# A pre-LN attention and ternary-FFN block: work moved between engines, fewer DMAs, and new orders

## The chip, the cores and the metric

One core of one Trainium2 chip. The metric is the device time of one execution in microseconds; before the change it is 169.34 us (median of 3 runs, 168.92 to 169.75). PE is TensorE, DVE VectorE, ACT ScalarE, POOL GpSimd, SP the engine that issues all DMAs here.

## What is computed

Four batches of 512 tokens, width 256, 16 heads of 16, FFN width 1024, all float32:

```python
y = layernorm(x)
Q, K, V = relu(y @ Wq.T + bq), relu(y @ Wk.T + bk), y @ Wv.T + bv
Q, K = Q * decay, K * decay                  # decay = exp(-pos / n)
KV, Ksum = einsum('bhnd,bhne->bhde', K, V), K.sum(over tokens)
out = einsum('bhnd,bhde->bhne', Q, KV) / (einsum('bhnd,bhd->bhn', Q, Ksum) + 1e-6)
x = x + out @ Wo.T + bo
y2 = layernorm(x)
wu, wg, wd = ternary(W_up), ternary(W_gate), ternary(W_down)   # sign pattern times mean(|W|)
x = x + (silu(y2 @ wu.T) * (y2 @ wg.T)) @ wd.T
```

## The kernel before

The program is written engine by engine: one list of calls for each of PE, DVE, ACT, POOL and SP, each call a small function with its own semaphore waits. Each engine takes its list strictly in order, so the order of the calls, written out by hand, is the schedule. A function's arguments are a part `j` (half of the 512 tokens), a chunk `e` (one of 8 chunks of 128 of the FFN width) and the batch `b`.

Precision is kept by splitting operands: a "hi" part (rounded by ACT's copy, functions `high_of_...`) and a "lo" part (the difference, `low_of_...` on POOL or DVE). A product is then hi by hi, hi by lo and lo by hi. So between two products of PE there is nearly always an ACT copy and a POOL or DVE subtraction.

Head of the program (batch 0): `mean_of_weight` (PE) and `centre_weight` (DVE) take the mean out of Wk and Wq, `high_of_weight` (ACT) and `low_of_weight` split them (that of Wk on DVE, L838; that of Wq on POOL, L416); `turn_x0` (PE) transposes x. `project_k` and `project_q` run `project` (L1208): for each pair of token tile and chunk the hi by hi and the hi by lo product in turn, then the four lo by hi products; before the first one, PE waits for all of w_lo (L1227, L1235). Then `sum_k` (sum of k over the tokens, in PSUM), `copy_ksum` (ACT, to SBUF), `high_kx` and `low_kx` (k times x), `sum_kv`, `mask_kv` (DVE: kv_full, then kvT), `q_times_ksum`, `sum_q`, `find_z`, `normalise_q` (DVE), `turn_qz` (PE), `fold_wo`, `attend` (PE), `add_attention` (DVE). `sum_abs`, `sum_scale`, `find_scale`, `round_weight`, `sign_weight` make the ternary weights beside it, `scale_of_out` (DVE, L997) the product of their scales. `keep_warm` (L1431) issues products of zeros on PE, for no result.

Second half of a batch: `norm2_stats`, `norm2_var`, `rstd2_of` (POOL), `norm2`, `high_of_y2`, `low_of_y2` and then, for batches 1 to 3, DMA transposes on SP (L364 to L367): four per batch, one for each of hi and lo and each half of the tokens, each with its own semaphore. `up(e, b)` and `gate(e, b)` (L1361) wait at e = 0 for the two hi transposes, run two products, wait for the two lo ones and run two more. `silu_of_up` (ACT), `hidden` (DVE), `high_of_hidden`, `low_of_hidden` and `down` follow, chunk by chunk; work of batch b + 1's attention is threaded between the chunks of batch b. `finish` (DVE) adds the result, SP stores it: one store per batch, three for the last.

Loads are all issued at the start on SP, Wk first. Transposes and stores stand on SP's queue after them in order of batch.

## Time and profile before

| What | Value |
|---|---|
| median of 3 runs | 169.34 us (168.92 to 169.75) |
| the profiled execution, own time | 169.14 us |
| its span in the trace | 167.3 us (1.84 less) |
| PE busy | 157.5 us, 94% |
| DVE, POOL, ACT busy | 124.4 (74%), 100.0 (60%), 91.3 us (55%) |
| chain that ended last, by engine | PE 69%, POOL 11%, DVE 9%, ACT 5% |
| DMA | 12.24 MB, mean 73 GB/s |

Times in rows are from the start of the span. A busy PE includes the keep_warm products. A matmul's duration overlaps the next one's, so what one costs is the distance between starts. "Idle before <- releaser" tells how long the engine waited before an instruction and what it waited for.

### The profile page before, as it was taken

How to read it: one execution, taken by the hardware profiler on the slowest of the kernel's cores; microseconds unless marked ns; L12 is line 12 of the kernel's file. 1: busy time of each engine (PE TensorE's matmuls, PEld its weight loads, DVE VectorE, ACT ScalarE, POOL GpSimd, SP SyncE). 2: the span in 40 equal slices, each digit the busy share in tenths (PEclk: the TensorE clock that was granted, in tenths of full speed). 3: DMA queues.
4: the chain of work that ended last, by engine and by line, in shares of the span. 5: the costliest groups of instructions: out<-in, count | busy, mean ns of one | idle time of the engine just before them, and what ended most of it. 6: DMA issues, size and time to landing. Idle time of an engine off the chain costs nothing.

```text
span 167.3 us, 2808 instructions
## 1 busy us (share of the span) xinstructions
PE 157.5 (94%) x1016; PEld 113.7 (68%) x1016; DVE 124.4 (74%) x242; ACT 91.3 (55%) x156; POOL 100.0 (60%) x101
## 2 busy tenths in 40 slices
PE   6979999999897999999999999999999999999980
PEld 2678788968664697767756885768877566555670
DVE  0599898899999839889998687849788773453171
ACT  3329693699376643894566227543461662546430
POOL 2489569938969585389794964863083450534500
PEclk9999999999999999999999999999999999999998
DMA  5999960000000000230003000410003033030003
GB/s 149 340 421 419 411 268 2 2 4 0 0 2 0 2 4 0 56 70 4 0 2 125 4 0 0 95 35 0 0 0 125 4 63 63 2 125 4 0 0 127
DMA packets 9710, 12.24 MB, mean 73 GB/s; under 512 B 6880, under 2 KB 7136, under 8 KB 9312
## 3 DMA queue, kind: packets, MB, share of 16 engines
q1 hardware_dynamic: 9696, 12.06, 21.0%
q8 instruction: 8, 0.13, 0.3%
q14 instruction: 6, 0.05, 0.1%
HBM read 8.39 MB, written 2.10 MB: 63 GB/s over the span
## 4 chain that ended last, share of the span: by engine, by line
PE 69%; POOL 11%; DVE 9%; ACT 5%; issue 2%; DVEq 0%; POOLq 0%
PE down L1408 8%; PE down L1407 8%; PE gate L1370 7%; PE up L1370 7%; PE up L1375 7%; PE gate L1375 7%; POOL k_lo L430 3%; PE down L1433 2%; POOL rstd L405 2%; PE bank_a L1335 2%; DVE stats L809 2%; POOL rounded L444 1%; DVE rounded L994 1%; ACT qgT L650 1%; POOL decayed_b L390 1%
## 5 line engine op out<-in xcount | busy, mean ns | idle before, releaser
L462 POOL TENSOR_TENSOR hid_lo<-hid,hid_hi 128x512 f16<-128x512 f32 x27 | 32.4, 1203 | 32.8 <-ACT hid_hi L638 32.8
L630 ACT ACTIVATE silu<-up,up_scale 128x512 f32<-128x512 f32 x32 | 21.8, 685 | 21.2 <-PE up L1375 21.2
L960 DVE SCALAR_TENSOR_TENSOR hid<-silu,hid_scale,gate 128x512 f32<-128x512 f32 x31 | 22.9, 742 | 12.4 <-ACT silu L630 8.8
L1407 PE MATMUL down<-qdT,hid_hi 128*128 128x256 f16 x120 | 27.8, 273 | 0.0
L1408 PE MATMUL down<-qdT,hid_lo 128*128 128x256 f16 x120 | 27.7, 273 | 0.0
L638 ACT CAST hid_hi<-hid 128x512 f16<-128x512 f32 x31 | 19.1, 616 | 15.7 <-DVE hid L960 10.3
L1407 PEld LDWEIGHTS down<-qdT,hid_hi 128*128 128x128 f16 x120 | 11.7, 98 | 3.8 <-issue 0.3
L414 POOL TENSOR_TENSOR y_lo<-y,y_hi 128x512 fp32r<-128x512 f32 x8 | 12.7, 1596 | 2.7 <-ACT y_hi L560 2.7
L1408 PEld LDWEIGHTS down<-qdT,hid_lo 128*128 128x128 f16 x120 | 11.8, 98 | 3.6
L430 POOL TENSOR_TENSOR k_lo<-kq,k_hi 128x512 fp32r<-128x512 f32 x8 | 10.3, 1292 | 4.2 <-ACT kq L589 4.2
L809 DVE BATCH_NORM_STATS2 stats<-x_all 128x6 f32<-128x256 f32 x32 | 11.5, 414 | 0.2
L824 DVE TENSOR_SCALAR y<-x_all,mv,rstd 128x256 f32<-128x256 f32 x20 | 10.4, 565 | 0.5 <-POOL rstd L401 0.4
L405 POOL TENSOR_TENSOR rstd<-var,minus_half 128x4 f32<-128x4 f32 x4 | 6.3, 1565 | 6.4 <-DVE var L820 6.4
L1370 PE MATMUL up<-rounded,quT 128*128 128x512 f16 x32 | 9.6, 380 | 0.0
L1370 PE MATMUL gate<-rounded,qgT 128*128 128x512 f16 x32 | 9.5, 380 | 0.0
L1375 PE MATMUL up<-rounded,quT 128*128 128x512 f16 x32 | 9.5, 379 | 0.0
L1375 PE MATMUL gate<-rounded,qgT 128*128 128x512 f16 x32 | 9.5, 379 | 0.0
L425 POOL TENSOR_TENSOR xT_lo<-xT_raw,xT_hi 128x512 fp32r<-128x512 f32 x6 | 8.4, 1398 | 1.5 <-ACT xT_hi L579 1.5
L1370 PE MATMUL up<-y2T_even,quT 128*128 128x512 f16 x28 | 8.4, 380 | 0.6 <-DVE hid L960 0.6
L967 DVE TENSOR_TENSOR hid_lo<-hid,hid_hi 128x512 f16<-128x512 f32 x4 | 4.0, 1011 | 6.3 <-ACT hid_hi L638 6.3
L455 POOL TENSOR_TENSOR xb<-x_all,cst 128x512 f32<-128x512 f32 x8 | 8.8, 1094 | 0.0
L1370 PE MATMUL gate<-y2T_even,qgT 128*128 128x512 f16 x28 | 8.4, 380 | 0.3 <-DVE hid L960 0.3
(215 smaller groups left out, 410.6 us busy)
## 6 DMA issues: line engine op xcount, KB each, us to landing
xT_raw<-in_xT_dram SPq DMA_DIRECT2D x3, 512.0 KB, 13.9
x_all<-in_x_dram SPq DMA_DIRECT2D x3, 512.0 KB, 14.6
out_dram<-x_all SPq DMA_DIRECT2D x3, 512.0 KB, 2.6
wu_raw<-in_w_up_dram SPq DMA_DIRECT2D x1, 1024.0 KB, 7.2
...
x_all<-in_x_dram SPq DMA_DIRECT2D x2, 256.0 KB, 4.4
...
```

Source lines behind the costliest of these rows:

```text
L414: nc.gpsimd.tensor_tensor(y_lo[:, t], y[:, t], y_hi[:, t].bitcast(F32), ALU.subtract).then_inc(s_y_lo, 1)
L430: nc.gpsimd.tensor_tensor(k_lo[:, t], k[:, t], k_hi[:, t].bitcast(F32), ALU.subtract).then_inc(s_k_lo, 1)
L462: nc.gpsimd.tensor_tensor(hid_lo[:, i], hid[:, i], hid_hi[:, i], ALU.subtract).then_inc(s_hid_lo, 1)
L630: nc.scalar.activation(silu[:, e % 2], up_ps[e % 2][:], ACT.Silu, scale=up_scale[:]).then_inc(s_silu, 1)
L638: nc.scalar.copy(hid_hi[:, e % HID_BUFS], hid[:, e % HID_BUFS]).then_inc(s_hid_hi, 1)
L809: nc.vector.bn_stats(stats[:, t], rows(x_all, b)[:, t])
L824: last = nc.vector.tensor_scalar(dst[:, t], rows(x_all, b)[:, t], mv[:, t, 0:1], rstd[:, t:t + 1], ALU.subtract, ALU.mult)
L960: nc.vector.scalar_tensor_tensor(hid[:, e % HID_BUFS], silu[:, e % 2], hid_scale[:], gate_ps[e % 2][:], ALU.mult, ALU.mult).then_inc(s_hid, 1)
L1370: mm(out_, w[:, d, part(e, P)], turned(0, d, b), start=d == 0, stop=False)
L1375: last = mm(out_, w[:, d, part(e, P)], turned(1, d, b), start=False, stop=d == DH - 1)
L1407: mm(ps, hid_hi[:, e % HID_BUFS, tok], qdT[:, e], start=e == 0 and (own or t % 2 == 0), stop=False, skip_group_check=True)
L1408: return mm(ps, hid_lo[:, e % HID_BUFS, tok], qdT[:, e], start=False, stop=e == E - 1, skip_group_check=True)
```

## The change

- `low_of_weight(0)` moves from DVE to POOL. `project` runs in three steps: all hi by hi, then all hi by lo, then all lo by hi; the wait for w_lo moves from before the first product to before the second step (batch 0).
- On PE the mean of Wk comes before the eight first keep_warm products; the other warm products are spread anew (26 in all, 28 before).
- `q_times_ksum(0)` reads ksum from PSUM and waits for `sum_k` alone; `copy_ksum(0)` then waits for it.
- Two DMA transposes per batch, one of hi and one of lo, each of twice the size, with one semaphore each; the last batch's result goes out in two stores, not three.
- `scale_of_out` moves from DVE to ACT, as three instructions; `finish(., 0)` waits for it.
- All five orders are new. POOL's `rstd_and_shift(2)` and `(3)` get waits, since the variances come earlier.

```diff
         @block.sync
-                    for j in range(2):
-                        sp.wait_ge(ready, b * 2 + j + 1)
-                        sp.dma_start_transpose(y2T[(b + 1) % 2][n][:, part(j, T)], y2_part[n][:, part(j, SEQ)]).then_inc(y2T_in[n][j], 16)
+                    sp.wait_ge(ready, b * 2 + 2)
+                    sp.dma_start_transpose(y2T[(b + 1) % 2][n], y2_part[n]).then_inc(y2T_in[n], 16)
...
-            for n, t in enumerate((slice(0, 2), slice(2, 3), slice(3, 4))):
-                sp.wait_ge(s_out, LAST * 2 + n + 1)
...
+            for j in range(2):
+                sp.wait_ge(s_out, LAST * 2 + (1, 3)[j])
...
         @block.gpsimd
                 pool.wait_ge(s_var1, b + 1)
+                if b == 2:
+                    pool.wait_ge(s_k, 4)
+                    pool.wait_ge(s_q, 4)
+                if b == 3:
+                    pool.wait_ge(s_kq, T)
...
             decay_biases(0)
+            low_of_weight(0)
...
             low_of_weight(1)
-            low_of_y(0, 0)
             low_of_k(0, 0)
             low_of_k(1, 0)
+            low_of_y(0, 0)
             low_of_y(1, 0)
...
         @block.scalar
                 act.wait_ge(s_ksumps, b + 1)
+                if b == 0:
+                    act.wait_ge(s_q_ksum, 1)
...
+            def scale_of_out():
+                act.wait_ge(inv_done, 3)
+                nc.scalar.mul(ug_scale[:], scale[:, 0:1], scale[:, 1:2]).then_inc(s_ug_scale, 1)
+                act.wait_ge(s_ug_scale, 1)
+                nc.scalar.mul(ugd_scale[:], ug_scale[:], scale[:, 2:3]).then_inc(s_ug_scale, 1)
+                act.wait_ge(s_ug_scale, 2)
+                nc.scalar.mul(out_scale[:], ugd_scale[:], 1.0 / HID_SCALE).then_inc(s_out_scale, 1)
...
-            sum_abs(2, wd_raw)
             high_of_qz(0, 0)
             high_of_qz(1, 0)
+            sum_abs(2, wd_raw)
...
         @block.vector
-                dve.wait_ge(s_ksum, b + 1)
-                nc.vector.scalar_tensor_tensor(q_ksum[:], q, 0.0, ksum[:].unsqueeze(1).broadcast_to([P, T, D]),
+                if b:
+                    dve.wait_ge(s_ksum, b + 1)
+                else:
+                    dve.wait_ge(s_ksumps, 1)
+                at = ksum[:] if b else ksum_ps[0][:, D:2 * D]
+                nc.vector.scalar_tensor_tensor(q_ksum[:], q, 0.0, at.unsqueeze(1).broadcast_to([P, T, D]),
...
             hidden(2, 0)
+            mask_kv(1)
             round_weight(2, wd_raw)
+            low_of_qz(0, 1)
             hidden(3, 0)
-            mask_kv(1)
-            low_of_qz(0, 1)
...
         @block.tensor
                 pe.wait_ge(s_xT_hi, 2 * b + 2 if b else j + 1)
+                if b == 0:
+                    pe.wait_ge(s_w_hi, n + 1)
                 for ps, tok, i in pairs:
                     for d in range(DH):
                         mm(ps, xT_hi[:, d, tok], w_hi[:, d, c], start=i == 0 and d == 0, stop=False, skip_group_check=True)
+                if b == 0:
+                    pe.wait_ge(s_w_lo[n], 1)
+                for ps, tok, i in pairs:
+                    for d in range(DH):
                         mm(ps, xT_hi[:, d, tok], w_lo[:, d, c], start=False, stop=False, skip_group_check=True)
...
-            project_k(0, 1)
-            sum_kv(0)
-            sum_scale(1)
-            project_k(1, 1)
+            sum_scale(1)
+            keep_warm(2, down_ps[1])
+            sum_kv(0)
             turn_qz(0, 0)
             turn_qz(1, 0)
+            project_k(0, 1)
             fold_wo(0)
...
+            attend(0, 1)
+            attend(1, 1)
             down(0, 0)
             down(1, 0)
             project_kq(0, 2)
             project_kq(1, 2)
+            down(2, 0)
             project_kq(2, 2)
             project_kq(3, 2)
+            gate(6, 0)
+            up(6, 0)
+            up(7, 0)
             gate(7, 0)
+            down(3, 0)
+            high_kx(0, 2)
             up(0, 1)
```

**Order 1: PE at the start of the program**, before (gate0 and gate1 are PSUM banks that hold the weights' means, bank_a and bank_b the transposes of x, up0 the first half of k):

```order
L1433 MATMUL down1<-warm 128x512 x8
L1197 MATMUL gate0<-wk_raw,mean_of 128x256 x2
L1205 MATMUL bank_a<-cst,x_all 128x128 x4
L1205 MATMUL bank_b<-cst,x_all 128x128 x4
L1197 MATMUL gate1<-wq_raw,mean_of 128x256 x2
L1216 MATMUL up0<-w_hi,xT_hi 128x256
L1217 MATMUL up0<-w_lo,xT_hi 128x256
```

and in the change:

```order
L1208 MATMUL gate0<-wk_raw,mean_of 128x256 x2
L1444 MATMUL down1<-warm 128x512 x8
L1216 MATMUL bank_a<-cst,x_all 128x128 x4
L1216 MATMUL bank_b<-cst,x_all 128x128 x4
L1208 MATMUL gate1<-wq_raw,mean_of 128x256 x2
L1229 MATMUL up0<-w_hi,xT_hi 128x256 x4
L1234 MATMUL up0<-w_lo,xT_hi 128x256 x4
L1238 MATMUL up0<-w_hi,xT_lo 128x256 x4
L1229 MATMUL up1<-w_hi,xT_hi 128x256 x4
```

The mean of Wk has moved ahead of the eight warm products, and the products of w_hi and w_lo, which took turns, stand in groups of four.

**Order 2: DVE in batch 0, from the bias of q on**, before (gate0 and gate1 hold q, up0 and up1 the sums behind the weights' scales, down0 ksum; stats1, mv1, minus_mean1 are the first norm of batch 1):

```order
L866 SCALAR_TENSOR_TENSOR kq<-gate0,decayed_rstd1,decayed_b 128x256 x2
L866 SCALAR_TENSOR_TENSOR kq<-gate1,decayed_rstd1,decayed_b 128x256 x2
L988 TENSOR_SCALAR scale<-up1 128x1
L990 RECIPROCAL inv_scale<-scale 128x1
L881 SCALAR_TENSOR_TENSOR q_ksum<-kq,ksum 128x1024
L886 TENSOR_REDUCE q_sum<-q_ksum 128x64
L809 BN_STATS stats1<-x_all 128x6 x4
L890 TENSOR_SCALAR den<-q_sum 128x64
L892 RECIPROCAL z<-den 128x64
L815 BN_AGGR mv1<-stats1 128x2 x4
L819 TENSOR_SCALAR minus_mean1<-mv1 128x4
L820 TENSOR_SCALAR var1<-mv1 128x4
```

and in the change:

```order
L877 SCALAR_TENSOR_TENSOR kq<-gate0,decayed_rstd1,decayed_b 128x256 x2
L877 SCALAR_TENSOR_TENSOR kq<-gate1,decayed_rstd1,decayed_b 128x256 x2
L896 SCALAR_TENSOR_TENSOR q_ksum<-kq,down0 128x1024
L901 TENSOR_REDUCE q_sum<-q_ksum 128x64
L1005 TENSOR_SCALAR scale<-up1 128x1
L1007 RECIPROCAL inv_scale<-scale 128x1
L905 TENSOR_SCALAR den<-q_sum 128x64
L907 RECIPROCAL z<-den 128x64
L911 SCALAR_TENSOR_TENSOR qz<-kq,z 128x1024
L827 BN_STATS stats1<-x_all 128x6 x2
L1005 TENSOR_SCALAR scale<-up0 128x1
L1007 RECIPROCAL inv_scale<-scale 128x1
```

q_ksum reads PSUM, and stands ahead of the first scale; the chain to qz now runs without batch 1's stats and variance between its steps, which come behind it.

**Order 3: SP's transposes and first stores**, before (y2_hi_done and y2_lo_done count the halves of the hi and the lo part; sizes are partitions by tiles by 128):

```order
L367 DMA_TRANSPOSE rounded<-rounded 128x4x128 [waits y2_hi_done] x2
L367 DMA_TRANSPOSE rounded<-rounded 128x4x128 [waits y2_lo_done] x2
L369 DMA out_dram<-x_all 128x1024 [waits out_done]
L367 DMA_TRANSPOSE y2T_even<-rounded 128x4x128 [waits y2_hi_done] x2
L367 DMA_TRANSPOSE y2T_even<-rounded 128x4x128 [waits y2_lo_done] x2
```

and in the change:

```order
L368 DMA_TRANSPOSE rounded<-rounded 128x8x128 [waits y2_hi_done]
L368 DMA_TRANSPOSE rounded<-rounded 128x8x128 [waits y2_lo_done]
L370 DMA out_dram<-x_all 128x1024 [waits out_done]
L368 DMA_TRANSPOSE y2T_even<-rounded 128x8x128 [waits y2_hi_done]
L368 DMA_TRANSPOSE y2T_even<-rounded 128x8x128 [waits y2_lo_done]
```

Each pair of transposes has become one of twice the size, which waits for both halves.

## Rows read from the trace of the kernel before

**Rows 1.** The page, part 1: busy us, share of the span and instructions of each engine.

```profile
PE 157.5 (94%) x1016; PEld 113.7 (68%) x1016; DVE 124.4 (74%) x242; ACT 91.3 (55%) x156; POOL 100.0 (60%) x101
```

**Rows 2.** Stretches: length; busy us of PE, PEld, DVE, ACT, POOL; granted clock; DMA.

```profile
0.00:4.79 4.79, 3.39 (x8) 1.37 (x9) 0.00 (x0) 1.49 (x2) 1.80 (x13) 1.00 0.58 148
29.52:43.17 13.65, 12.87 (x99) 10.83 (x100) 12.65 (x33) 11.84 (x20) 10.30 (x10) 1.00 0.01 2
43.17:61.70 18.53, 17.65 (x113) 12.71 (x113) 15.22 (x27) 10.91 (x18) 14.90 (x13) 1.00 0.01 2
74.25:111.54 37.29, 36.89 (x231) 26.45 (x229) 29.55 (x50) 19.20 (x36) 29.72 (x26) 1.00 0.11 29
```

**Rows 3.** Timeline of PE, later: start us, us, instruction, [idle before <-releaser].

```profile
29.52 0.36 PE L1348 MATMUL bank_b<-m_hi,qz_hi 128*128 128x256 f32 x1
...
43.17 0.36 PE L1291 MATMUL bank_b<-k_hi,y_hi 128*128 128x256 f32 x1 [0.43 <-POOL k_lo L430]
...
70.23 0.40 PE L1251 MATMUL bank_b<-w_hi,xT_hi 128*128 128x512 f32 x1
...
71.63 0.28 PE L1407 MATMUL down<-qdT,hid_hi 128*128 128x256 f16 x1
...
72.52 0.59 PE L1370 MATMUL gate<-y2T_even,qgT 128*128 128x512 f16 x2
...
73.38 0.27 PE L1407 MATMUL down<-qdT,hid_hi 128*128 128x256 f16 x1
```

**Rows 4.** Timeline of PE, first 10 us.

```profile
1.40 3.59 PE L1433 MATMUL down<-warm 128*128 128x512 f16 x8 [1.40 <-POOL warm L382]
4.79 1.31 PE L1197 MATMUL gate<-wk_raw,mean_of 128*128 128x256 f32 x4
6.03 0.63 PE L1205 MATMUL bank_a<-cst,x_all 128*128 128x128 f32 x4
...
9.45 0.39 PE L1216 MATMUL up<-w_hi,xT_hi 128*128 128x256 f32 x1 [1.03 <-DVE w_lo L842]
```

**Rows 5.** DMA issues: size, median us from issue to landing.

```profile
wk_raw<-in_wk_dram SPq DMA_DIRECT2D x1, 256.0 KB, 2.7
...
out_dram<-x_all SPq DMA_DIRECT2D x1, 256.0 KB, 2.0
out_dram<-x_all SPq DMA_DIRECT2D x2, 128.0 KB, 2.6
```

**Rows 6.** Timeline of POOL, batch 0.

```profile
13.65 1.29 POOL L414 TENSOR_TENSOR y_lo<-y,y_hi 128x512 fp32r<-128x512 f32 x1
14.89 2.64 POOL L430 TENSOR_TENSOR k_lo<-kq,k_hi 128x512 fp32r<-128x512 f32 x2
19.34 1.90 POOL L414 TENSOR_TENSOR y_lo<-y,y_hi 128x512 fp32r<-128x512 f32 x1 [1.80 <-ACT y_hi L560]
```

**Rows 7.** Timeline of DVE, batches 0 and 1.

```profile
18.85 1.22 DVE L881 SCALAR_TENSOR_TENSOR q_ksum<-kq,ksum 128x1024 f32<-128x1024 f32 x1
...
22.56 1.22 DVE L890 TENSOR_SCALAR den<-q_sum 128x64 f32<-128x64 f32 x1
...
27.04 0.42 DVE L910 TENSOR_TENSOR kvT<-kv_full,cst 128x256 f32<-128x256 f32 x1
...
46.42 1.10 DVE L998 TENSOR_TENSOR ug_scale<-scale 128x1 f32<-128x1 f32 x1
...
47.80 0.19 DVE L890 TENSOR_SCALAR den<-q_sum 128x64 f32<-128x64 f32 x1
...
51.07 2.04 DVE L994 TENSOR_SCALAR rounded<-wd_raw,inv_scale 128x2048 f32<-128x2048 f32 x1
```

**Rows 8.** SP: line L367 (ns min/median/max) and a plain load's issue.

```profile
L367 SPq DMA_TRANSPOSE rounded<-rounded x8: 1198/1264/1267, 68.1 to 138.1; - x8
...
DMA to landing us min/median/max: 2.4/2.5/2.5
...
3.53 0.43 SPq L353 DMA_DIRECT2D wu_raw<-in_w_up_dram  x1
```

More of the change, by code:

```diff
@@ L1051, in _ @@
             low_of_y2T(1)
+            find_scale(2)
+            norm1_var(2)
             bias_q(1, 1)
-            find_scale(2)
-            norm1_stats(1, 2)
             hidden(0, 0)
-            hidden(1, 0)
             q_times_ksum(1)
             sum_q(1)
-            scale_of_out()
+            hidden(1, 0)
             find_z(1)
             normalise_q(1)
-            norm1_stats(0, 2)
             hidden(2, 0)
+            mask_kv(1)
             round_weight(2, wd_raw)
+            low_of_qz(0, 1)
@@ L1080, in _ @@
+            bias_kq(1, 2)
             norm2(0, 1)
             norm2(1, 1)
-            bias_kq(1, 2)
             low_of_y2(0, 1)
+            hidden(5, 0)
+            bias_kq(2, 2)
+            bias_kq(3, 2)
             low_of_y2(1, 1)
-            bias_kq(2, 2)
             hidden(6, 0)
-            bias_kq(3, 2)
-            norm1_stats(1, 3)
+            norm1_var(3)
             hidden(7, 0)
-            low_of_hidden(0)
-            norm1_var(3)
             q_times_ksum(2)
-            hidden(0, 1)
@@ L1111, in _ @@
-            bias_kq(0, 3)
+            hidden(1, 1)
+            add_attention(0, 2)
+            hidden(2, 1)
+            add_attention(1, 2)
+            finish(0, 0)
+            norm2_stats(0, 2)
+            bias_kq(0, 3)
+            norm2_stats(1, 2)
+            finish(1, 0)
+            bias_kq(1, 3)
+            bias_kq(2, 3)
+            norm2_var(2)
+            hidden(3, 1)
+            bias_kq(3, 3)
             hidden(4, 1)
             norm2(0, 2)
-            bias_kq(1, 3)
+            hidden(5, 1)
@@ L1366, in up_or_gate @@
                 if b and e == 0:
-                    for j in range(2):
-                        pe.wait_ge(y2T_in[0][j], 16 * b)
+                    pe.wait_ge(y2T_in[0], 16 * b)
                 for d in range(DH):
@@ L1371, in up_or_gate @@
                 if b and e == 0:
-                    for j in range(2):
-                        pe.wait_ge(y2T_in[1][j], 16 * b)
+                    pe.wait_ge(y2T_in[1], 16 * b)
                 for d in range(DH):
@@ L1444, in _ @@
             project_k(1, 0)
-            keep_warm(WARM_PRODUCTS[1])
+            keep_warm(3, down_ps[1])
             project_q(0, 0)
@@ L1449, in _ @@
             sum_k(0)
+            high_kx(0, 0)
             sum_scale(0)
-            keep_warm(4, up_ps[0])
-            high_kx(0, 0)
+            keep_warm(WARM_PRODUCTS[1])
             high_kx(1, 0)
@@ L1542, in _ @@
             project_kq(2, 3)
+            gate(4, 1)
+            project_kq(3, 3)
+            down(0, 1)
+            down(1, 1)
+            up(5, 1)
+            gate(5, 1)
             up(6, 1)
-            project_kq(3, 3)
-            gate(5, 1)
             gate(6, 1)
+            high_kx(0, 3)
             down(2, 1)
+            sum_k(3)
+            low_kx(0, 3)
+            up(7, 1)
+            high_kx(1, 3)
+            down(3, 1)
+            low_kx(1, 3)
             gate(7, 1)
-            down(3, 1)
             down(4, 1)
-            up(7, 1)
-            high_kx(0, 3)
-            low_kx(0, 3)
-            sum_k(3)
+            sum_kv(3)
+            down(5, 1)
+            gate(0, 2)
             up(0, 2)
-            gate(0, 2)
-            high_kx(1, 3)
-            low_kx(1, 3)
-            down(5, 1)
+            turn_qz(0, 3)
+            turn_qz(1, 3)
             gate(1, 2)
+            up(1, 2)
+            fold_wo(3)
             down(6, 1)
-            sum_kv(3)
-            turn_qz(0, 3)
-            up(1, 2)
+            up(2, 2)
             down(7, 1)
-            turn_qz(1, 3)
-            fold_wo(3)
-            up(2, 2)
+            up(3, 2)
             gate(2, 2)
             attend(0, 3)
+            gate(3, 2)
             attend(1, 3)
-            gate(3, 2)
-            up(3, 2)
+            up(4, 2)
             down(0, 2)
             down(1, 2)
+            up(5, 2)
             gate(4, 2)
-            up(4, 2)
-            up(5, 2)
+            down(2, 2)
             gate(5, 2)
-            down(2, 2)
             up(6, 2)
+            gate(6, 2)
             down(3, 2)
-            gate(6, 2)
+            up(7, 2)
             gate(7, 2)
```

379 lines of the change are left out of this document (176 added, 203 removed).

## The prediction

> **What bounds the kernel.** I read the page's busy times first: PE works 157.5 of 167.3 us [rows 1]. The stretches then say where that share is real. From 43.17 us on PE has almost no gap: it idles 0.88 us in 43.17 to 61.70 and 0.40 us in 74.25 to 111.54 [rows 2], and the other stretches behind 43 us hold no gap. Before 43 us PE is filled up with keep_warm products, which compute nothing; there the chain of waits runs over POOL, DVE and ACT. So the time is: the moment at which PE is free to run through (now 43.17, when it starts high_kx(0,1) [rows 3]), plus fixed work of PE, plus every later gap, plus the tail of the last stores. The change removes no real product (26 warm ones for 28). It can only gain by a shorter chain ahead of 43 us or by smaller gaps, and lose by a new gap.
>
> **The sum is made against the profiled execution**: span 167.3, its own time 169.14, 0.20 below the median of the three runs (169.34). I walk the new orders by hand: each instruction starts when its engine has finished the one ahead and its inputs are there, with durations from the rows.
>
> **The start of PE (order 1).** Now the eight warm products run from 1.40 at 0.43 us each, which for 512 columns is 1.2 GHz (the granted-clock column reads 1.00 all the same [rows 2]); the mean of Wk at 4.79 is the first to run faster [rows 4], while a product of 512 columns later takes 0.215 (four of a gate in 0.86 [rows 3]). In the change the mean comes first. Wk lands 2.7 us after its issue at 0.72 [rows 5], so PE starts at 3.45, not 1.40: four passes at 0.43 end at 5.2, and the eight warm ones stand in front of the transposes of x. If the clock again rises 3.8 us after the first product, at 7.3, they end at 7.9; if it doesn't, at 8.7. The transposes, which now start at 6.03 when x lands, so start 1.9 to 2.6 us later. Little of it is lost: project_k(0,0), now at 9.45 behind DVE's w_lo [rows 4], starts its first step without w_lo and can run at 9.7. I take +0.25. w_lo of Wk takes on POOL what y_lo takes there (1.29 [rows 6]) and ends near 8.2, ahead of PE and of the variance that POOL waits for next: hidden.
>
> **The k and q chain (order 2).** POOL does y_lo (1.29) before the two k_lo (2.64, ending at 17.53) [rows 6]; now after them. The second k_lo then waits for its relu at 15.65, not for POOL, and ends at 16.95: -0.6. q_times_ksum(0) starts at 18.85 [rows 7], behind sum_k, ACT's copy of ksum and find_scale(0); the copy and find_scale leave its path (0.4 each, partly beside each other), so it starts at about 17.7: -1.15. That copy itself waits in the new order for q_times_ksum, to 19.0. Queued behind it on ACT is sum_abs(1), at 19.3 (20.2 now, as two xT copies stand ahead of it); high_kx(1,0), which needs ksum, comes at 20.6. Hidden. Next, between q_sum and qz stand four stats and the variance of batch 1, and the den waits 1.0 us for POOL (1.22, but 0.19 where POOL is idle [rows 7]). In the new order the stats and the variance come behind qz, and POOL has nothing ready when den runs. qz is ready at 22.65. PE then isn't ready before 24.0, and mask_kv, now behind norm1_var(1), ends at 26.55: attend(0,0), now at 29.52 [rows 3], starts at 28.3: -1.2. PE has done the same real work by then, but for project_k(1,1), which follows.
>
> **29.5 to 43.2.** The same residual, stats, rstd2, norm2, turn_y2 chain, with two norm1_stats inserted and bias_q(1,1) moved behind. I get turn_y2(1) at 37.25 and high_kx(0,1) at 41.8: there the last k_lo no longer holds PE (0.43 now [rows 3]). **Lead 1.35 us.** PE idles 0.78 in this stretch now [rows 2], and fills 7 more warm products into it.
>
> **43 to 62.** scale_of_out leaves DVE (1.10 + 0.21 just before find_z(1) [rows 7]); on ACT it is three small instructions and two waits, some 0.8, at about 90 us where only finish(0,0) needs it: nothing. But low_of_qz(0,1), for which fold_wo(1) waits, now stands behind round_weight(2) (2.04 [rows 7]). I find PE waiting 0.45 at turn_qz(0,1) and 0.9 at fold_wo(1), 1.35 for 0.88 now: -0.47. Lead 0.9. The 0.40 at 88 us (turn_qz(1,2) behind mask_kv) goes, as the mask is done 0.6 us before PE gets there: **lead 1.3.** From 62 on I found every other input ready. POOL's three new waits are met when it arrives.
>
> **The transposes (order 3)** are the unknown. Each of the four per batch holds SP 1.20 to 1.27 us and lands 2.5 us after its issue [rows 8], so all four need 6.3 from the first. Two of double size: at the low end the issue costs the same 1.26, as plain DMAs' does (0.43 for 1024 KB [rows 8]), and only the data takes longer: the low half lands 3.8 us after the first issue (two issues, and the 1.24 from an issue's end to its landing) to 5.0 (that last part doubled), 4.4 in the middle. At the high end it doubles: 2.52 each, 6.3. In between, if 0.43 is fixed and the rest grows: 2.1 each, 5.45. What is needed: after attend(1,1) PE has four project_kq of 1.40, eight gates, ups and downs of 0.87, high_kx (0.95) and half of up(0,1) (0.43) before its low products: 14.0 us [rows 3]. The first transpose can be issued only when both halves of y2_hi are there (now when one is); ACT's second one stands behind high_of_hidden(5,0), and I get 9.5 us after attend(1,1). So a landing within 4.5 us costs nothing. After attend(1,3) it is 13.45 against 8.8, so 4.65; for batch 2 there is over 5. I take the low end, because no row here shows an issue that grows with the bytes: 0.
>
> **The tail.** Two last stores for three: the 256 KB one landed in 2.0, the 128 KB ones in 2.6 [rows 5], but the bytes and the last finish are the same. 0 to -0.5; I take -0.15, as the stores move their data back to back.
>
> **Sum:** 1.35 - 0.47 + 0.40 + 0.15 = 1.43 us; 169.14 - 1.43 = **167.7 us**. My own steps are worth 0.8 either way.
>
> **Rivals.** (a) **The transposes' issue grows with their size.** For it: a transpose of 128 KB holds SP 1.26, a plain DMA of eight times that 0.43 [rows 8], so something in it does grow. At 2.1 each PE waits 0.95 at up(0,1) and 0.8 at up(0,3): 169.4, no change. At 2.52: 1.8, 1.65 and 0.6 at gate(0,2), 4.05 together: 171.7, **slower**. It turns from gain to loss at about 2.0 each, and to over 0.5% slower at 2.2. The Trainium skill ("DMA: Bandwidth & Descriptors", section "Why a DMA increments its semaphore by 16 and not by 1") lists a transpose inside SBUF, for the generations before the newest, as one push per tile, 262,144 cycles for 8,192 tiles; by that rule this rival is what happens, and no run here shows two sizes yet.
>
> (b) **The head's lead is lost.** POOL's y_lo at 19.34 took 1.90, not 1.29, beside DVE's q_ksum of two SBUF operands [rows 6, 7]; the same can strike mask_kv's second step, kvT, of two SBUF operands (0.42 [rows 7]), which in the new order falls into POOL's rstd(1): up to +0.8. If also the clock rises late, +0.7: 169.2, no change. The Trainium skill ("SBUF — State Buffer", section "Who interferes with whom") says that a DVE instruction with two SBUF inputs and a GpSimd instruction that reads SBUF lock each other out for a whole instruction. By that rule q_times_ksum(0), with one operand in PSUM, no longer disturbs POOL, and kvT is delayed; the 1.90 agrees.
>
> (c) **More is gained**: the waits of 1.35 in 43 to 62 don't come: 166.4.
>
> **Numbers.** Forecast 0.47, (a) 0.28, half of it at each price, (b) 0.17, (c) 0.08. A measurement of this kernel can tell about 0.5% (0.85 us) from no change. Faster: nearly all of the forecast and (c), 0.52. Same: the half of (a) at 2.1, most of (b), little of the forecast, 0.28. Slower: the other half of (a) and tails, 0.20. The forecast alone would span 166.9 to 168.5. The range, 166.4 to 170.2, takes in (b), (c) and (a) up to an issue of about 2.25, and leaves 0.05 below and 0.13 above.
>
> **What would show it.** Right: q_times_ksum(0) near 17.7, attend(0,0) near 28.3, high_kx(0,1) near 41.8, transposes holding SP 1.3 each, PE without a gap over 0.3 us after 62. Wrong: transposes of 2 us and PE idle ahead of the low products of up(0,1) and up(0,3); kvT of 1 us; x's transposes after 8.7.

## The result and the profile after

The changed kernel takes **165.14 us** (median of 4 runs, 164.86 to 165.80) against 169.29 for the kernel before (4 runs): ratio 0.9752, 95% interval 0.9723 to 0.978. It is faster, as forecast, but by 4.15 us where 1.64 were forecast (167.7), and it lies below the range (166.4 to 170.2).

The profiled execution of the changed kernel is its slowest: 165.80 with a span of 164.0, while the other three have spans of 163.1 to 163.4. Against the profiled execution of before (169.14, span 167.3) it gains 3.3. The other 0.81 up to 4.15 are the distances of the two profiled executions from their medians (0.66 above, 0.15 below).

First the page's busy times (part 1) and four stretches of the trace (columns as in [rows 2]; the last one runs from high_kx(0,1) to the last product):

```profile
PE 156.1 (95%) x1014; PEld 114.8 (70%) x1014; DVE 116.3 (71%) x239; ACT 92.0 (56%) x159; POOL 96.9 (59%) x102
```

```profile
28.83:41.96 13.13, 13.02 (x108) 11.95 (x108) 11.43 (x36) 11.10 (x18) 10.73 (x10) 1.00 0.00 1
41.96:57.62 15.66, 15.66 (x104) 11.53 (x101) 13.61 (x23) 12.39 (x22) 12.57 (x12) 1.00 0.01 2
84.00:111.36 27.36, 26.92 (x172) 20.01 (x170) 21.32 (x35) 12.94 (x26) 19.49 (x17) 1.00 0.15 40
41.96:160.37 118.41, 117.97 (x755) 82.93 (x752) 83.76 (x151) 64.37 (x116) 65.42 (x59) 1.00 0.11 28
```

PE is now busy for 13.02 of the 13.13 us ahead of high_kx(0,1), warm products included, with no gap at all in 41.96 to 57.62, and one of 0.44 in 84.00 to 111.36. The same last row of the kernel before:

```profile
43.17:162.71 119.54, 118.26 (x752) 82.62 (x752) 88.91 (x158) 62.98 (x111) 69.52 (x60) 1.00 0.10 27
```

There 118.26 us of PE's time were busy behind high_kx(0,1), here 117.97. PE's timeline (columns as in [rows 3]) shows the moments that the forecast named:

```profile
3.49 2.04 PE L1208 MATMUL gate<-wk_raw,mean_of 128*128 128x256 f32 x4 [3.49 <-DMA wk_raw<-in_wk_dram]
...
5.33 3.62 PE L1444 MATMUL down<-warm 128*128 128x512 f16 x8
...
8.74 0.92 PE L1216 MATMUL bank_a<-cst,x_all 128*128 128x128 f32 x4
...
10.62 0.82 PE L1229 MATMUL up<-w_hi,xT_hi 128*128 128x256 f32 x4
...
28.83 0.36 PE L1361 MATMUL bank_b<-m_hi,qz_hi 128*128 128x256 f32 x1
...
41.96 0.36 PE L1304 MATMUL bank_b<-k_hi,y_hi 128*128 128x256 f32 x1
...
102.70 0.35 PE L1304 MATMUL bank_b<-k_hi,y_hi 128*128 128x256 f32 x1 [0.44 <-POOL k_lo L436]
```

| term | forecast | from the two traces |
|---|---|---|
| high_kx(0,1) starts earlier | 1.35 | 43.17 - 41.96 = 1.21 |
| waits of PE in the stretch behind it | -0.47 | 0.88 before, none now: +0.88 |
| the wait of 0.40 at 88 us | +0.40 | gone: +0.40 |
| a new wait at high_kx(0,3), 102.70 | 0 | -0.44 |
| PE busy behind high_kx(0,1) | 0 | 118.26 - 117.97 = +0.29 |
| from the start of the last product (162.44, now 160.10) to the end | 0.15 | 4.86 - 3.90 = +0.96 |
| sum | 1.43 | 3.30 |

So the lead and the 88 us came out near the forecast (the lead in part by luck, see point 3 of the section on why), PE has no long wait for a transpose, and two terms are wrong by over half a microsecond: the waits behind high_kx(0,1) (1.35 off) and the tail (0.8 off). Two smaller ones were not foreseen, -0.44 and +0.29; where the 0.29 of busy time comes from is open.

**The waits behind high_kx(0,1).** DVE in the changed kernel, then POOL in it, then POOL, DVE and PE in the kernel before (timelines):

```profile
18.54 1.22 DVE L896 SCALAR_TENSOR_TENSOR q_ksum<-kq,down 128x1024 f32<-128x1024 f32 x1 [0.19 <-PE down L1287]
...
26.23 0.43 DVE L925 TENSOR_TENSOR kvT<-kv_full,cst 128x256 f32<-128x256 f32 x1
...
43.05 1.21 DVE L896 SCALAR_TENSOR_TENSOR q_ksum<-kq,ksum 128x1024 f32<-128x1024 f32 x1
...
50.06 1.28 DVE L1011 TENSOR_SCALAR rounded<-wd_raw,inv_scale 128x2048 f32<-128x2048 f32 x1
```

```profile
25.77 1.02 POOL L411 TENSOR_TENSOR rstd<-var,minus_half 128x4 f32<-128x4 f32 x1 [0.18 <-DVE var L838]
...
41.83 1.30 POOL L420 TENSOR_TENSOR y_lo<-y,y_hi 128x512 fp32r<-128x512 f32 x1 [0.23 <-ACT y_hi L567]
...
43.09 2.05 POOL L411 TENSOR_TENSOR rstd<-var,minus_half 128x4 f32<-128x4 f32 x1
```

```profile
42.87 3.51 POOL L414 TENSOR_TENSOR y_lo<-y,y_hi 128x512 fp32r<-128x512 f32 x2
...
46.34 1.16 POOL L462 TENSOR_TENSOR hid_lo<-hid,hid_hi 128x512 f16<-128x512 f32 x1
...
50.94 1.08 POOL L455 TENSOR_TENSOR xb<-x_all,cst 128x512 f32<-128x512 f32 x1
```

```profile
43.33 1.92 DVE L881 SCALAR_TENSOR_TENSOR q_ksum<-kq,ksum 128x1024 f32<-128x1024 f32 x1
```

```profile
51.21 0.60 PE L1370 MATMUL up<-y2T_even,quT 128*128 128x512 f16 x2 [0.57 <-DVE hid L960]
...
53.83 0.60 PE L1370 MATMUL gate<-y2T_even,qgT 128*128 128x512 f16 x2 [0.28 <-DVE hid L960]
```

In the trace of before, q_times_ksum(1) took 1.92 from 43.33, beside y_lo on POOL, the first of which began at 42.87; round_weight(2) took 2.04 from 51.07 [rows 7], beside an xb that began at 50.94. PE's two waits there, 0.57 and 0.28, end with the `hid` that DVE does next. Now the two instructions take 1.21 and 1.28: y_lo(1,1) is all but over at 43.05, and POOL is idle at 50.06. What POOL starts just behind q_times_ksum(1) is its power of four columns, and that takes 2.05 instead of 1.02 (the row at 25.77). The forecast's walk kept the durations of the old trace: it names 2.04 for round_weight(2), and 1.92 is the row for q_times_ksum(1). They were what these instructions cost **in that order**.

**The transposes** (the changed kernel's line L368, ns min/median/max):

```profile
L368 SPq DMA_TRANSPOSE rounded<-rounded x4: 1239/1314/1335, 67.1 to 135.6; - x4
L368 SPq DMA_TRANSPOSE y2T_even<-rounded x2: 1232/1235/1238, 106.8 to 108.2; - x2
...
DMA to landing us min/median/max: 3.1/3.2/3.3
```

An issue of 1024 columns holds SP 1.23 to 1.34 us where 512 held it 1.20 to 1.27 [rows 8]: the low end of the forecast. It lands 3.1 to 3.3 after it, so the second of a pair lands some 4.5 after the first one's issue, where the forecast had 4.4 in the middle and no cost up to 4.5. It just fits. Rival (a) is not what happens at these sizes. The row of the Trainium skill that the prediction cites ("DMA: Bandwidth & Descriptors", section "Why a DMA increments its semaphore by 16 and not by 1"), one push per tile, is for 8,192 tiles; by the measurement here twice the columns did not take twice the issue.

**The tail.** The last stores land 2.1 after their issue (max 2.1); in the trace of before, 2.0, 2.1 and 3.0. That 3.0 is most of the 0.96; the runs on the tail below say why.

### The profile page after: what moved, and what is told of

It is laid out like the page before. It is cut to its first block, busy times and chain, and to the rows that moved or that the text cites. A ratio compares the mean times of both kernels' runs of the same rounds, so it can differ in the third digit from the quotient of the medians.

```text
span 164.0 us, 2798 instructions
## 1 busy us (share of the span) xinstructions
PE 156.1 (95%) x1014; PEld 114.8 (70%) x1014; DVE 116.3 (71%) x239; ACT 92.0 (56%) x159; POOL 96.9 (59%) x102
## 4 chain that ended last, share of the span: by engine, by line
PE 85%; DVE 4%; ACT 4%; DMA 2%; POOL 2%; issue 1%; DVEq 1%; ACTq 0%
PE down L1418 7%; PE up L1382 7%; PE up L1386 7%; PE gate L1382 7%; PE down L1419 7%; PE gate L1386 7%; PE down L1444 4%; PE gate L1208 2%; PE bank_b L1336 2%; PE bank_a L1348 2%; DMA wk_raw<-in_wk_dram 2%; PE bank_b L1304 1%; PE bank_b L1361 1%; PE bank_b L1365 1%; PE bank_a L1304 1%; PE bank_a L1313 1%
## 5 line engine op out<-in xcount | busy, mean ns | idle before, releaser
L592 ACT ACTIVATE k_hi<-kq 128x512 fp32r<-128x512 f32 x8 | 5.0, 628 | 12.3 <-DVE kq L885 11.2
L420 POOL TENSOR_TENSOR y_lo<-y,y_hi 128x512 fp32r<-128x512 f32 x8 | 10.3, 1289 | 0.2 <-ACT y_hi L567 0.2
L842 DVE TENSOR_SCALAR y<-x_all,mv,rstd 128x256 f32<-128x256 f32 x20 | 8.6, 474 | 0.0
L1382 PE MATMUL up<-y2T_even,quT 128*128 128x512 f16 x28 | 8.4, 380 | 0.0
L1386 PE MATMUL up<-y2T_even,quT 128*128 128x512 f16 x28 | 8.3, 379 | 0.0
```

The costliest lines, as they stand in the source:

```text
L420: nc.gpsimd.tensor_tensor(y_lo[:, t], y[:, t], y_hi[:, t].bitcast(F32), ALU.subtract).then_inc(s_y_lo, 1)
L1382: mm(out_, w[:, d, part(e, P)], turned(0, d, b), start=d == 0, stop=False)
L1386: last = mm(out_, w[:, d, part(e, P)], turned(1, d, b), start=False, stop=d == DH - 1)
```

## Experiments

Times are medians; ratios are to the kernel before, run on the same chip. The changed kernel itself is the reference of each undoing: 165.14 and, below, 165.22.

### DVE and POOL

**collide**: POOL gets work beside q_times_ksum(1) and round_weight(2).

```diff
+            def collide(n):
+                nc.gpsimd.tensor_tensor(scrap[:, n], wvo_raw[:, :, 0:D], wvo_raw[:, :, 0:D], ALU.subtract)
...
             low_of_y(1, 1)
+            pool.wait_ge(wvo_in, 16)
+            collide(0)
+            collide(1)
             rstd_and_shift(2)
...
             low_of_hidden(0, 0)
+            pool.wait_ge(s_kv, 2)
+            collide(2)
             low_of_hidden(1, 0)
```

> The changed kernel with three subtractions more on POOL (128x512, two SBUF operands, into a tile that nobody reads): two beside q_times_ksum(1), one beside round_weight(2) on DVE. No work of the reference is left out. Theory (the durations 1.92 and 2.04 that the forecast took from the trace of before held a contention of DVE with POOL that the new order avoids): q_times_ksum(1) takes 1.9 instead of 1.21, round_weight(2) 2.0 instead of 1.28, and PE gets the waits that were forecast, about 0.6 at turn_qz(0,1) and 0.6 to 0.7 at fold_wo(1), 1.3 together: 166.4 us. Rival (DVE's durations there follow from something else, as the operands or their place in the order): 1.2 and 1.3 as now, no wait, 165.1 us.

166.14 us (165.62 to 166.92), ratio 0.9821 (0.9794 to 0.9849): 0.9 to 1.0 slower, and not by the way expected. DVE's timeline, then POOL's:

```profile
42.83 1.21 DVE L905 SCALAR_TENSOR_TENSOR q_ksum<-kq,ksum 128x1024 f32<-128x1024 f32 x1
...
49.12 1.44 DVE L934 TENSOR_TENSOR kvT<-kv_full,cst 128x256 f32<-128x256 f32 x1
...
50.48 1.28 DVE L1020 TENSOR_SCALAR rounded<-wd_raw,inv_scale 128x2048 f32<-128x2048 f32 x1
```

```profile
42.87 3.07 POOL L472 TENSOR_TENSOR scrap<-wvo_raw 128x512 f16<-128x512 f32 x2
...
49.12 1.15 POOL L469 TENSOR_TENSOR hid_lo<-hid,hid_hi 128x512 f16<-128x512 f32 x1
...
50.63 2.02 POOL L472 TENSOR_TENSOR scrap<-wvo_raw 128x512 f16<-128x512 f32 x1 [0.36 <-DVE kvT L934]
```

q_times_ksum(1) began at 42.83, 0.04 ahead of POOL, and kept its 1.21; POOL paid, 3.07 for two (one alone takes 1.04, below). round_weight(2) began at 50.48, 0.15 ahead, and kept 1.28; POOL took 2.02. But kvT, started together with hid_lo at 49.12, took 1.44 instead of 0.42: it ended 0.29 behind hid_lo (49.12 + 1.15 = 50.27). PE then waits 0.17 at turn_qz(1,1) and 0.31 at fold_wo(1). These 0.48 are only part of it: from high_kx(0,1) to the end this trace takes 0.7 more than the changed kernel's (122.75 and 122.04), and the medians differ by 0.9 to 1.0. The rest is open. So an overlap costs one of the two, and which one is not fixed by engine. That made the next run's theory.

**collide2**: the extra subtraction starts ahead of DVE's instruction.

```diff
             low_of_k(1, 1)
+            pool.wait_ge(wvo_in, 16)
+            pool.wait_ge(s_y_hi, 4)
+            nc.gpsimd.tensor_tensor(scrap[:], wvo_raw[:, :, 0:D], wvo_raw[:, :, 0:D], ALU.subtract)
             low_of_y(1, 1)
```

> The changed kernel with one subtraction more on POOL (128x512, two SBUF operands, into a tile that nobody reads), ahead of low_of_y(1,1), so that this one starts at 42.9, just ahead of q_times_ksum(1) at 43.05. No work of the reference is left out. Theory (of two such instructions the one that starts later waits for the other's end, whichever engine it is on; in the run collide DVE's started first and POOL paid): q_times_ksum(1) takes 2.2 to 2.4 instead of 1.21, qz is 1.1 us later, and PE waits about 1.0 at turn_qz(0,1): 166.1 us. Rival (DVE always goes first, or its operands don't matter): 1.2, no wait, 165.2 us.

167.22 us (166.59 to 167.95), ratio 0.9886 (0.986 to 0.9911): 2.0 slower. DVE, POOL, and PE's wait:

```profile
42.03 2.24 DVE L900 SCALAR_TENSOR_TENSOR q_ksum<-kq,ksum 128x1024 f32<-128x1024 f32 x1
...
47.29 2.07 DVE L915 SCALAR_TENSOR_TENSOR qz<-kq,z 128x1024 f32<-128x1024 f32 x1
```

```profile
40.90 1.04 POOL L499 TENSOR_TENSOR scrap<-wvo_raw 128x512 f16<-128x512 f32 x1 [0.31 <-ACT y_hi L571]
...
41.89 1.30 POOL L421 TENSOR_TENSOR y_lo<-y,y_hi 128x512 fp32r<-128x512 f32 x1
...
47.13 1.15 POOL L469 TENSOR_TENSOR hid_lo<-hid,hid_hi 128x512 f16<-128x512 f32 x1 [0.51 <-ACT hid_hi L659]
```

```profile
49.42 0.66 PE L1330 MATMUL bank_a<-cst,qz 128*128 128x128 f32 x4 [1.84 <-DVE qz L915]
```

y_lo began at 41.89 and ended at 43.19; q_times_ksum(1) began at 42.03 and took 2.24, that is 1.16 up to the end of y_lo and 1.08 more. The delay made a second meeting: hid_lo began at 47.13, qz (two SBUF operands) at 47.29, and qz took 2.07 instead of 1.23. The two delays, 1.03 and 0.84, make up PE's wait of 1.84 at turn_qz(0,1). The expected size was 1.0, since the second meeting was not foreseen. The theory holds: of two such instructions the later one waits for the earlier one's end. The wait at turn_qz(0,1) is thereby shown; round_weight(2) kept 1.28 in both runs, so the 0.9 that was forecast at fold_wo(1) rests on the same reading of its 2.04 and was not made again.

The Trainium skill ("SBUF — State Buffer", section "Who interferes with whom") calls the port pair that DVE and GpSimd share an exclusive lock, and says: "Issue order, not op shape, decides who blocks." The rows of collide and collide2 agree with it. The prediction had cited this section, but only for kvT and q_times_ksum(0), not for the durations that it carried over. For kvT the price did not come, and here a row differs from the rule and decides: kvT, with two SBUF operands, took 0.43 at 26.23 beside a power on POOL that had begun at 25.77 and took 1.02.

**q_from_copy**: q_times_ksum(0) reads ACT's copy in SBUF.

```diff
-                if b == 0:
-                    act.wait_ge(s_q_ksum, 1)
...
-                if b:
-                    dve.wait_ge(s_ksum, b + 1)
-                else:
-                    dve.wait_ge(s_ksumps, 1)
-                at = ksum[:] if b else ksum_ps[0][:, D:2 * D]
+                dve.wait_ge(s_ksum, b + 1)
```

> The changed kernel with q_times_ksum(0) reading ACT's copy of ksum in SBUF instead of PSUM, the orders as they are. Theory (reading PSUM saves the copy, 0.4, and keeps DVE clear of POOL's low_of_y(1,0), which starts at 18.85): q_times_ksum(0) starts at 19.0 instead of 18.5 and takes about 2.3 instead of 1.22, qz is 1.5 us later, and high_kx(0,1) 1.0 to 1.5 later: 166.3 us. Rival (only the copy is saved): it takes 1.22, and the kernel is 0.4 slower: 165.6 us.

166.67 us (166.30 to 167.59), ratio 0.9859 (0.9832 to 0.9885): 1.5 slower. DVE, then PE:

```profile
18.25 2.15 DVE L890 SCALAR_TENSOR_TENSOR q_ksum<-kq,ksum 128x1024 f32<-128x1024 f32 x1 [1.07 <-ACT ksum L600]
```

```profile
25.58 1.06 PE L1320 MATMUL up<-cst,qz 128*128 128x128 f32 x8 [1.48 <-DVE inv_scale L1001]
```

q_times_ksum(0) took 2.15 instead of 1.22, beside POOL's second y_lo, and PE then waits 1.48 at turn_qz(0,0). It started at 18.25, against 17.45 in collide2, whose transposes of x began 0.2 earlier. So the operand in PSUM is worth about 1.5 us in this order: some 0.6 for the copy, and 0.93 because with one SBUF operand DVE keeps clear of POOL here.

**scale_on_dve**: the three multiplications of the output scale leave ACT for two instructions on DVE behind sum_q(1).

```diff
             sum_q(1)
+            scale_of_out()
             hidden(1, 0)
```

> The changed kernel with scale_of_out on DVE again, behind sum_q(1) as before. Theory (the instruction itself is short; its 1.10 in the trace of before was a wait for POOL's hid_lo, which began just ahead of it, and POOL now works there on operands of its own at another time): 0.2 and 0.2 and two waits, 0.4 to 0.5 together, and since turn_qz(0,1) follows qz without slack, PE waits 0.4 there: 165.6 us. Rival (1.10 and 0.21 again): 166.4 us. If find_z(1) has slack there: 165.2 us.

165.67 us (164.95 to 166.03), ratio 0.9803 (0.9776 to 0.983): 0.45 to 0.5 above the change, which these runs can't tell from nothing, as the intervals overlap. The trace does not show the wait of 0.4 that was expected: from high_kx(0,1) to the last product it has 118.15 us, the change 118.14. The two instructions took 0.15 and 0.21 (0.44 with their waits), not 1.10 and 0.21 [rows 7]: the 1.10 too was a wait for POOL, where a hid_lo had begun at 46.34.

### The start of PE

**after_again**: the changed kernel once more.

> The changed kernel itself, to see how far its profiled execution (165.80 us, span 164.0) stands from its other runs (164.86 to 165.17, spans 163.1 to 163.4). Theory: the difference lies ahead of project_k(0,0): in the profiled execution the transposes of x began at 8.74, the late end of the forecast, and where the granted clock rises earlier they begin near 7.9 and the span is some 0.8 us shorter. Rival: the head is alike in every execution and the 0.7 us lies elsewhere. Time expected 165.1 us, ratio to the kernel before 0.975.

165.22 us (164.93 to 165.96), ratio 0.9772 (0.9748 to 0.9796); profiled 165.66, span 163.9, the transposes of x at 8.77. So this trace shows the same late start again. An early one appears in traces of other kernels here whose code is the same up to some 40 us: the transposes of x began at 7.60 (four_transposes), 7.69 (collide2) and 7.76 (scale_on_dve), and high_kx(0,1) at 41.08, 40.96 and 41.12; where they began at 8.74 to 8.87 (the changed kernel twice, collide, three_stores) it began at 41.75 to 42.12; four_and_three lies between (8.28 and 41.18). In each the eight warm products start at 5.2 to 5.5; in the late ones all eight take 0.43 each (1.2 GHz for 512 columns), in the early ones they need 2.2 to 2.4 in all, as most of them run at the faster rate (0.215, 2.4 GHz). The granted-clock column reads 1.00 in both, so the rate is read from the products. The executions of the changed kernel without a trace that are 0.6 to 0.9 shorter in span fit the early start; that is argued, as they have no trace.

**warm_first**: the warm products stand ahead of mean_of_weight(0) again.

```diff
-            pe.wait_ge(mean_filled, 1)
-            mean_of_weight(0)
             pe.wait_ge(warm_zeroed, 1)
             keep_warm(WARM_PRODUCTS[0])
+            pe.wait_ge(mean_filled, 1)
+            mean_of_weight(0)
```

> The changed kernel with the eight warm products ahead of mean_of_weight(0) on PE again. Theory (in the change the late start of PE, 3.5 instead of 1.4, puts the clock's rise and the transposes of x late and costs more than the 0.25 of the forecast): the transposes of x begin near 6.1 instead of 8.8, project_k(0,0) near 8.2 instead of 10.6, and of these 2.4 us about 1 reaches high_kx(0,1), which starts near 41.0: 164.2 us. Rival (the forecast: the head is bound by w_lo, rstd and POOL, and the late start costs 0.25): 165.0 us.

164.38 us (163.54 to 164.62), ratio 0.9703 (0.9678 to 0.9727): 0.8 **faster** than the change. PE's timeline:

```profile
1.40 3.37 PE L1444 MATMUL down<-warm 128*128 128x512 f16 x8 [1.40 <-POOL warm L383]
...
6.22 0.63 PE L1216 MATMUL bank_a<-cst,x_all 128*128 128x128 f32 x4 [0.59 <-DMA x_all<-in_x_dram]
...
8.18 0.83 PE L1229 MATMUL up<-w_hi,xT_hi 128*128 128x256 f32 x4
...
39.91 0.36 PE L1304 MATMUL bank_b<-k_hi,y_hi 128*128 128x256 f32 x1
```

The transposes of x begin at 6.22, project_k(0,0) at 8.18 (10.62 in the change), high_kx(0,1) at 39.91. So the chain behind passes most of the late start on, not 0.25 of it: of 2.44 us against the changed kernel's trace 2.05 reach high_kx(0,1), and against the traces with an early start it comes 1.1 to 1.2 earlier. The change's new start of PE costs 0.8 us in the median.

### The transposes

**four_transposes**: four of half the size per batch, with a semaphore each, as before.

```diff
-                    sp.wait_ge(ready, b * 2 + 2)
-                    sp.dma_start_transpose(y2T[(b + 1) % 2][n], y2_part[n]).then_inc(y2T_in[n], 16)
+                    for j in range(2):
+                        sp.wait_ge(ready, b * 2 + j + 1)
+                        sp.dma_start_transpose(y2T[(b + 1) % 2][n][:, part(j, T)], y2_part[n][:, part(j, SEQ)]).then_inc(y2T_in[n][j], 16)
```

> The changed kernel with four transposes of half the size per batch, as before the change. Theory (two issues of 1.3 finish sooner than four of 1.26 once the orders bring the low products of up(0,1) and up(0,3) forward): the last landing comes 5.0 us after the issue of the second high half instead of 4.6, PE waits 0.4 to 0.5 more at up(0,1) and 0.4 at up(0,3): 165.9 us. Rival (the transposes are hidden either way): 165.1 us.

166.52 us (166.04 to 167.24), ratio 0.985 (0.9824 to 0.9877): 1.3 slower. PE's waits:

```profile
71.38 0.59 PE L1389 MATMUL up<-rounded,quT 128*128 128x512 f16 x2 [0.50 <-DMA rounded<-rounded]
...
112.84 0.59 PE L1389 MATMUL gate<-y2T_even,qgT 128*128 128x512 f16 x2 [0.33 <-DMA y2T_even<-rounded]
...
139.63 0.59 PE L1389 MATMUL up<-rounded,quT 128*128 128x512 f16 x2 [0.34 <-DMA rounded<-rounded]
```

0.50 and 0.34 at up(0,1) and up(0,3), as expected, and 0.33 more at gate(0,2): 1.17. With the new orders four issues come too late; the merged ones just fit (in the changed kernel's trace the low products of up(0,1) start 0.52 behind the ones before them, where 0.43 is usual).

### The tail

**three_stores**: the last three stores (256, 128, 128 KB) in the changed kernel.

```diff
-            for j in range(2):
-                sp.wait_ge(s_out, LAST * 2 + (1, 3)[j])
+            for n, t in enumerate((slice(0, 2), slice(2, 3), slice(3, 4))):
+                sp.wait_ge(s_out, LAST * 2 + n + 1)
```

> The changed kernel with three last stores (256, 128 and 128 KB) instead of two of 256 KB. Theory (the third store lands 3.0 us after its issue, as in the trace of before, where the second of two takes 2.1): 0.9 us slower, 166.0 us. Rival (the forecast's 0.15 for this part): 165.3 us.

165.44 us (165.10 to 166.04), ratio 0.9785 (0.9761 to 0.9808): 0.2 to 0.3 slower, which these runs can't tell from nothing, nor from the forecast's 0.15. The third store lands in 2.2. The 0.96 comes from elsewhere.

**before_again**: a second trace of the kernel before.

> The kernel before, for a second trace of it. In the first trace its third last store took 3.0 us to land and the tail behind the last product 4.6 us; the changed kernel with three last stores showed 2.2 and 3.7. Theory: the 3.0 was one execution's, so this trace shows 2.1 to 2.2 and a span near 166.5 unless the head differs. Rival: the kernel before always ends so, 3.0 again. In both, q_times_ksum(1) takes 1.9 and round_weight(2) 2.0, and PE waits 0.5 to 0.6 and 0.3 behind them.

One run, 168.94 us, span 167.1. The third store needs 2.9 again, q_times_ksum(1) 1.93, round_weight(2) 2.03, and PE waits 0.57 and 0.27. So these are not one execution's.

**before_two_stores**: the kernel before with the change's two last stores (the diff above the other way round).

> The kernel before with two last stores of 256 KB instead of three. The changed kernel with three stores was only 0.2 us slower than with two, yet both traces of the kernel before show its third store landing after 2.9 to 3.0 us, and there 2.2. Theory (the third small store is dear in the kernel before): the last store lands in 2.1, the tail behind the last product shrinks from 4.6 to 3.7, and the kernel gains 0.9: 168.4 us. Rival (the late landing follows from something else in the kernel before, and two stores keep it): 169.1 us.

168.88 us (168.38 to 169.75), ratio 1.0001 (0.9979 to 1.0023): no change. The second store now takes 3.1. The theory falls: it isn't the third store.

**four_and_three**: four transposes and three stores in the changed kernel (both diffs above).

> The changed kernel with four transposes per batch and three last stores, so that its DMA issues are those of the kernel before, 33 on SP's queue (the changed kernel has 26, with three stores 27, with four transposes 32). Theory (the late landing needs both, four transposes per batch and three stores): the third store lands in 3.0, and the kernel is 0.9 to 1.1 slower than with four transposes alone (166.5): 167.5 us. Rival (the number of issues doesn't matter): 2.2, 166.7 us.

166.71 us (166.27 to 166.92), ratio 0.9862 (0.9838 to 0.9885); the third store lands in 2.1. The number of issues is not it either.

What sets the kernel before apart stands in the DMA view of its last microseconds, 162 to 168 (first row the busy tenths of the DMA engines in slices of 0.15 us, second GB/s, then the queues: packets, MB, share):

```profile
DMA  0000000000002999989999610010000000000000
GB/s 0 0 0 0 0 0 0 0 0 0 0 0 82 355 341 382 437 280 335 348 321 335 219 62 0 14 14 7 7 14 0 0 0 0 0 0 0 0 0 0
...
q14 instruction: 1, 0.01, 0.3%
```

A fetch of code on q14, 8 KB, lies among the last store's packets (between 165.25 and 165.5), and the store's packets behind it trickle at 7 to 14 GB/s for about 1 us. In the changed kernel the same view has the fetch at 165.1, behind the span's end:

```profile
DMA  9849999200000000000020000000000000000000
GB/s 396 301 150 396 396 382 369 96 0 0 0 0 0 0 0 0 0 0 0 0 55 0 0 0 0 0 0 0 0 0 0 0 0 0 0 0 0 0 0 0
```

**pad_all, pad_dve, pad_act, pad_pool**: the kernel before, with 16 waits on a semaphore that is long set at the start of three engines, or of one.

```diff
+            for _ in range(16):
+                dve.wait_ge(warm_zeroed, 1)
             centre_weight(0)
```

> The kernel before with 16 waits more at the start of DVE, ACT and POOL, all on a semaphore that is long set, so that nothing is waited for and only the code behind them lies 16 instructions further on. Theory (in the kernel before the last fetch of code, 8 KB on the queue q14, falls among the packets of the last store, near 165 us, and holds its landing up to 2.9 to 3.0; in the changed kernel it comes after the end): the fetch moves to an earlier time, the last store lands in 2.1 to 2.2, the tail behind the last product is 3.7 instead of 4.6, and the kernel gains 0.8: 168.4 us. Rival (the fetch is there by chance and the tail is long for another reason): 169.2 us.

> The same 16 waits on DVE alone, to see which engine's code the queue q14 brings. Theory: if it is DVE's, the fetches on q14 and the last store's landing change as with all three; if not, both stay as in the kernel before (3.0).

> The same 16 waits on ACT alone. Theory: if q14 brings ACT's code, its fetches and the last store's landing change as with all three; if not, both stay (3.0).

> The same 16 waits on POOL alone. Theory: if q14 brings POOL's code, its fetches and the last store's landing change as with all three; if not, both stay (3.0).

pad_all: 168.71 us (167.97 to 169.12), ratio 0.9963 (0.994 to 0.9986), with the fetch at 161 to 162 and all stores landing in 2.0 to 2.1. One run each of the others: 168.90 (DVE), 169.55 (ACT), 169.41 (POOL). The landing of the last three stores with the waits on DVE, on ACT and on POOL:

```profile
DMA to landing us min/median/max: 2.0/2.1/2.1
...
DMA to landing us min/median/max: 2.0/2.1/2.8
...
DMA to landing us min/median/max: 2.0/2.1/3.0
```

Only DVE's waits bring it to 2.1; with ACT's and POOL's the fetch stays at 165 to 166 and the last store takes 2.8 and 3.0. q14 has six fetches in the kernel before, near 30.5, 49, 58.5, 85, 142.5 and 165 us. DVE's waits bring those at 30.5, 85 and 165 to 26, 79.5 and 161.5, ACT's those at 49 and 142.5 to 42.5 and 137.5, POOL's the one at 58.5 to 50.5; the others move by 1 at most. So the fetch that hits the last store is of DVE's code. The change takes low_of_weight(0) and scale_of_out off DVE (242 busy instructions became 239), and the fetch now falls behind the end. That the one follows from the other is argued: in scale_on_dve, with scale_of_out on DVE again, it still falls behind the end. From the start of the last product to the end it takes 4.78 to 4.92 us in the five traces with the fetch among the store's packets, 3.96 and 3.98 with DVE's waits (pad_dve, pad_all), and 3.90 in the changed kernel: some 0.9 of the 0.96 go with the fetch. Of the whole time pad_all gains 0.6 by its ratio (0.2 to 1.0); its waits also put high_kx(0,1) 0.2 later.

The Trainium skill ("Runtime: NRT & Kernel Launch", section "Instruction fetch mechanics") states that a sequencer fetches code over a DMA queue of its own and that crossing a block is mostly hidden. PE's waits in the trace of before are all put down to POOL and DVE, none to a fetch, which agrees; the one beside the last store, which nothing hides, is not hidden.

### A version that beats both

**swap_warm_first**: warm_first, and on POOL low_of_k(1,3) ahead of add_halves_of_k(3).

```diff
-            add_halves_of_k(3)
             low_of_k(1, 3)
+            add_halves_of_k(3)
```

> A version that may beat both: the changed kernel with the warm products ahead of mean_of_weight(0) again (164.38 us alone), and on POOL low_of_k(1,3) ahead of add_halves_of_k(3), since PE waits 0.44 at high_kx(0,3) for it in every trace of the change. Theory: that wait goes and nothing takes its place, as sum_k(3) comes 2 us later: 163.95 us. Rival (k_tiles is late at sum_k(3), or DVE and POOL meet elsewhere): 164.4 us.

**163.46 us** (162.98 to 163.66), ratio 0.9667 (0.9644 to 0.969): 1.7 below the change. All waits of PE that its trace shows:

```profile
PE down L1444 <- POOL warm L383: 1.4, 1, 1.4
PE gate L1234 <- POOL w_lo L426: 0.7, 1, 0.7
```

The wait at high_kx(0,3) is gone, and none behind 14 us is left. That the median fell by 0.9 against warm_first, and not by 0.44, is left open; from high_kx(0,1) to the last product the traces differ by 0.40 (117.68 and 118.08), and both traced executions took 163.66.

## Why the prediction was wrong in size

1. **What bounds the kernel**: right. The time followed PE's freedom to run through, and the table of terms adds up on that view.
2. **The start of PE, "+0.25"**: mis-sized. Its times came out at the late end (transposes of x at 8.74 of 7.9 to 8.7; project_k(0,0) at 10.62, not 9.7), and warm_first shows 0.8 in the median. The step "little of it is lost" set project_k(0,0) against its old 9.45, where DVE's w_lo held it. But the change takes that bound away (w_lo on POOL, the first step without it), and without the late start project_k(0,0) comes at 8.18 in warm_first. The 0.25 was 2.4 against that. When the products turn to the faster rate differs from trace to trace, so the 7.9 could not be counted on.
3. **The k and q chain and the lead of 1.35**: its size came out (1.21 in the trace, 2.1 to 2.2 in traces with an early start), but by luck. Two errors nearly cancel: the late start cost 2.05 at high_kx(0,1) by the traces of the change and of warm_first, and without it the lead is 43.17 - 39.91 = 3.26, where the forecast had some 1.6 (1.35 and the 0.25 of the start). In the trace attend(0,0) came at 28.83, not 28.3, and the stretch behind it shrank by 0.52 (13.65 to 13.13), not by 0.15. PSUM as operand gave more than the copy that the forecast counted: 1.5 by q_from_copy.
4. **43 to 62, "0.45 at turn_qz(0,1) and 0.9 at fold_wo(1)"**: this step failed. The 1.35 of waits did not come; none is there. That is rival (c), given 0.08. The step moved instructions and kept their durations, though the 1.92 and the 2.04 held waits for POOL's instructions that in the new order lie elsewhere. Two paragraphs earlier the forecast had read this very effect off `den` in batch 0 (1.22, but 0.19 where POOL is idle), and it did not ask the same of batch 1. collide2 shows the wait at turn_qz(0,1) come back when POOL starts first. The 1.10 of scale_of_out held such a wait too, so taking it off DVE was worth less than it seemed.
5. **"From 62 on I found every other input ready"**: missed one wait, 0.44 at high_kx(0,3), where k_pair of POOL stands ahead of the last k_lo. Swapping them removes it.
6. **The transposes**: right, with nearly no slack, and the rival that held 0.28 is refuted by the rows. The forecast costed the merging at nothing. In the new order it is worth 1.3.
7. **The tail, "0 to -0.5; I take -0.15"**: for the stores within what these runs can tell (0.2 to 0.3 by three_stores, none by before_two_stores); wrong for the tail, 0.96, where the fetch of DVE's code is some 0.9. Nothing in the forecast's rows pointed at it.
